# Routing stages of a macaron transformer layer: the order of a chunk's work on five engines

### What does this kernel compute?

```python
x = x + 0.5 * ffn(layernorm(x), w_router, b_router, w1, b1, w2, b2)
x = x + attn(layernorm(x), sin, cos, w_qkv, b_qkv, w_proj, b_proj)   # ends with out @ w_proj + b_proj
x = x + 0.5 * ffn(layernorm(x), w_router, b_router, w1, b1, w2, b2)

def ffn(x, ...):                          # 8 experts, top 2, capacity 1.25 * n / e
    gates = softmax(x @ w_router + b_router)
    topv, topi = top_k(gates, 2)
    pos = cumsum(one_hot(topi))[...] - 1  # a token's place in its expert's queue
    keep = pos < cap
    buf = zeros((e, cap, d)).at[e_flat, posc].add(where(keep, x[tok], 0))
    h = gelu(einsum('ecd,edf->ecf', buf, w1) + b1)
    out = einsum('ecf,efd->ecd', h, w2) + b2
    ...                                   # gathered back, weighted by the gates
```

### What does the change do?

In both routing stages VectorE's body is put in another order: `choose` of chunk c now stands ahead of `normalise` of chunk c+1, and `place` ahead of `residual` and the statistics of chunk c+2. ScalarE empties the transposes of chunk c+1 after the exponential and the row copy of chunk c. GpSimd's `norm_rstd` of chunk c+2 stands between the two halves (first choice, second choice) of chunk c's indirect DMAs. In TensorE's body `prefix` goes ahead of `norm_turn`, and in routing 1 `attend` is cut in two halves around `prefix`. In routing 1 `divide` works on chunk c+3 at the end of body c in place of chunk c+2 at its start, with one call more in the head.

```diff
@@ -507,11 +507,11 @@
 
                 @block.tensor
                 def _(pe):
-                    def attend(c, q):
+                    def attend(c, q, g):
 
                         pe.wait_ge(o_made, c + 1)
                         wait(pe, x_ready, c)
-                        for j in range(CT):
+                        for j in (2 * g, 2 * g + 1):
                             for k in range(KD):
                                 ins = nc.tensor.matmul(pY[:, j // 2, j % 2, :], onT[q][:, k, j * P:(j + 1) * P], wp[:, k, :],
                                                        start=(k == 0), stop=(k == KD - 1))
@@ -539,8 +539,9 @@
 
                     def head():
                         if project:
-                            attend(0, 0)
-                            attend(1, 1)
+                            for c in range(2):
+                                for g in range(2):
+                                    attend(c, c, g)
                         else:
                             start.tensor(pe)
                         norm_turn(pe, nb, 0, 0)
@@ -550,11 +551,12 @@
                         for q in range(2):
                             c = 2 * i + q
                             if project and not last:
-                                attend(c + 2, q)
+                                attend(c + 2, q, 0)
+                            prefix(c, q)
+                            if project and not last:
+                                attend(c + 2, q, 1)
                             if not (last and q):
                                 norm_turn(pe, nb, c + 1, 1 - q)
-                            prefix(c, q)
-                            if not (last and q):
                                 score(c + 1, 1 - q)
                     pair_loop(pe, None, head, body, NCH // 2)
                     if not project:
@@ -569,14 +571,14 @@
                     def body(i, last):
                         for q in range(2):
                             c = 2 * i + q
-                            if not (last and q):
-                                evacuate(c + 1, 1 - q)
                             act.wait_ge(less_made, c + 1)
                             nc.scalar.activation(ex[q][:], less[q][:], ACT.Exp).then_inc(exped, 1)
                             act.wait_ge(nb.normed, c + 1)
                             wait(act, scattered[q], 128 * i)
                             nc.scalar.activation(rows[q][:, :, :, 0:D], nb.xn[q][:].unsqueeze(1).to_broadcast([P, 2, CT, D]),
                                                  ACT.Copy).then_inc(row_copied, 1)
+                            if not (last and q):
+                                evacuate(c + 1, 1 - q)
 
                     def head():
                         if not project:
@@ -588,20 +590,21 @@
 
                 @block.gpsimd
                 def _(pool):
-                    def scatter(c, q):
-                        pool.wait_ge(routed, c + 1)
-                        hold(pool, row_copied, c + 1, passed[1])
-                        for k in range(2):
-                            for j in range(CT):
-                                nc.gpsimd.indirect_dma_start(
-                                    out=slots, out_offset=bass.IndirectOffsetOnAxis(ap=dest[q][:, k, j:j + 1], axis=0),
-                                    in_=rows[q][:, k, j, :], in_offset=None).then_inc(scattered[q], 16)
+                    def scatter(c, q, k):
+                        if k == 0:
+                            pool.wait_ge(routed, c + 1)
+                            hold(pool, row_copied, c + 1, passed[1])
+                        for j in range(CT):
+                            nc.gpsimd.indirect_dma_start(
+                                out=slots, out_offset=bass.IndirectOffsetOnAxis(ap=dest[q][:, k, j:j + 1], axis=0),
+                                in_=rows[q][:, k, j, :], in_offset=None).then_inc(scattered[q], 16)
 
                     def body(i, last):
                         for q in range(2):
+                            scatter(2 * i + q, q, 0)
                             if not last:
                                 norm_rstd(pool, nb, 2 * i + q + 2, q)
-                            scatter(2 * i + q, q)
+                            scatter(2 * i + q, q, 1)
 
                     def head():
                         if not project:
@@ -722,6 +725,8 @@
                         residual(1, 1, 0)
                         normalise(0, 0)
                         norm_stats(nb, steps, 1, 1)
+                        if project:
+                            divide(2, 0, 1)
                         if not project:
                             dve.wait_ge(consts, CONSTS)
                             dve.wait_ge(start.first_loaded, 48)
@@ -729,18 +734,18 @@
                     def body(i, last):
                         for q in range(2):
                             c = 2 * i + q
-                            if project and not last:
-                                divide(c + 2, q, i + 1)
+                            choose(c, q)
                             if not (last and q):
                                 normalise(c + 1, 1 - q)
-                            choose(c, q)
+                            place(c, q, i)
                             if not last:
                                 residual(c + 2, q, i + 1)
                                 norm_stats(nb, steps, c + 2, q)
-                            place(c, q, i)
                             if project and isinstance(i, int) and c == 0:
                                 dve.wait_ge(den_loaded, 16)
                                 nc.vector.reciprocal(den[:], den[:]).then_inc(den_inv, 1)
+                            if project and c + 3 < NCH:
+                                divide(c + 3, 1 - q, (c + 3) // 2)
                     pair_loop(dve, steps, head, body, NCH // 2)
                     if not project:
                         tables.vector(dve)
```

### What does the profiler show before the change?

The page is one execution under the profiler, slowest core; times in us unless marked ns, Lnnn a source line. Parts: engine busy times, 40 slices in busy tenths (PEclk is TensorE's granted clock), DMA queues, the critical chain, the costliest instruction groups (busy, mean ns, idle before and its releaser), DMA issues. The chain is left out here.

```text
span 2337.1 us, 41805 instructions
## 1 busy us (share of the span) xinstructions
PE 2088.2 (89%) x16881; PEld 1172.9 (50%) x16881; DVE 1940.8 (83%) x3710; ACT 1324.1 (57%) x1453; POOL 547.9 (23%) x596
## 2 busy tenths in 40 slices
PE   4569996968999999999999999999999985639998
PEld 3469995533333333333333333333333334539998
DVE  5657774968999999999999999999999916737775
ACT  2323331210777777777777777777777781223332
POOL 5745554861000000000000000000000003635554
PEclk9979998985999999999999999999999997769999
DMA  7624445343000000010010000000001013514442
GB/s 252 221 64 122 120 120 128 135 158 89 6 33 21 23 34 28 16 35 33 9 38 33 13 31 33 24 19 33 30 14 39 9 42 119 174 65 113 112 110 56
DMA packets 99299, 161.01 MB, mean 69 GB/s; under 512 B 15524, under 2 KB 70116, under 8 KB 95972
## 3 DMA queue, kind: packets, MB, share of 16 engines
q1 hardware_dynamic: 78980, 124.35, 15.9%
q0 software_dynamic: 17664, 27.41, 6.0%
q10 hardware_dynamic: 2464, 6.60, 0.7%
HBM read 94.15 MB, written 67.85 MB: 69 GB/s over the span
## 5 line engine op out<-in xcount | busy, mean ns | idle before, releaser
L1387 DVE TENSOR_REDUCE mx<-pM 128x1 f32<-128x512 f32 x2032 | 1275.1, 683 | 43.8 <-PE pM L981 43.1
L1374 ACT ACTIVATE big<-pS 128x1024 f32<-128x1024 f32 x1024 | 1048.9, 1025 | 330.6 <-PE pS L1306 323.3
L1322 PE MATMUL pOv<-big,vh 128*32 128x256 f32 x8192 | 658.4, 393 | 15.8 <-ACT oe L1364 13.0
L981 PE MATMUL pM<-hk,hq 48*128 48x512 f32 x2032 | 590.4, 510 | 11.5 <-DVE mx L1387 3.5
L981 PEld LDWEIGHTS pM<-hk,hq 48*128 48x128 f32 x2032 | 237.8, 187 | 463.3 <-DVE mx L1387 442.0
L1306 PE MATMUL pS<-hq,hk 50*128 50x512 f32 x2048 | 459.7, 404 | 2.3 <-DMA hq<-mt 2.3
L1322 PEld LDWEIGHTS pOv<-big,vh 128*32 128x32 f32 x8192 | 162.7, 108 | 391.8 <-issue 212.2
L1442 POOL CAST mp<-mx 128x16 fp32r<-128x16 f32 x32 | 6.3, 197 | 1296.1 <-DVE mx L1395 1296.1
L871 ACT ACTIVATE hfe<-pHe,b1ce 128x640 f32<-128x640 f32 x128 | 101.9, 796 | 268.3 <-issue 195.7
L1306 PEld LDWEIGHTS pS<-hq,hk 50*128 50x128 f32 x2048 | 224.4, 188 | 19.7 <-issue 19.3
L596 POOL DMA_INDIRECT slots<-rowsr,destr x128 | 128.3, 1002 | 49.1 <-issue 37.6
(11 more groups left out here) (160 smaller groups left out, 2675.8 us busy)
## 6 DMA issues: line engine op xcount, KB each, us to landing
W<-L_ffn_w SPq DMA_DIRECT2D x32, 1024.0 KB, 8.4
XEe<-slots SPq DMA_DIRECT2D x16, 645.0 KB, 4.4
qk_parts<-spl SPq DMA_DIRECT2D x16, 512.0 KB, 2.8
qk_parts<-W SPq DMA_DIRECT2D x16, 512.0 KB, 2.8
hq<-qk_parts SPq DMA_DIRECT2D x32, 256.0 KB
hk<-qk_parts SPq DMA_DIRECT2D x32, 256.0 KB
attn<-oe SPq DMA_DIRECT2D x64, 128.0 KB
slots<-empty ACTq DMA_DIRECT2D x8, 645.0 KB, 10.8
```

The costliest lines, as they stand in the source:

```text
L981: return nc.tensor.matmul(bank, q[r:r + QROWS, t * P:(t + 1) * P], k[r:r + QROWS, j * CHUNK:(j + 1) * CHUNK], start=True, stop=True)
L1322: ins = nc.tensor.matmul(pO[32 * j:32 * (j + 1), cols], vh[r // 2][:, u, e, :], pt[u % RING][:, g, e, cols], start=(u == 0 and part == 0), ...
L1374: nc.scalar.activation(pt[u % RING][:, g], pS[:, g], ACT.Exp, scale=DH ** -0.5).then_inc(exped, 1)
L1387: nc.vector.tensor_reduce(out=mx4[q][:, s:s + 1], in_=pM[:, bank[s], :], axis=AX.X, op=ALU.max).then_inc(m_reduced, 1)
```

### How fast was the old version?

| what | us |
|---|---|
| measured, median of 3 runs | 2341.17 |
| the profiled execution's own time | 2338.97 |
| its span in the profile | 2337.1 |
| VectorE busy over the span | 1940.8 (83%) |
| GpSimd busy over the span | 547.9 (23%) |
| routing 0: first indirect DMA of rows issued at, last at | 30.39, 119.10 |
| routing 0: first load of experts 0 at | 127.64 |
| routing 1: first VectorE instruction at | 1934.97 |
| routing 1: first indirect DMA of rows issued at, last at | 1966.61, 2066.02 |
| routing 1: first load of experts 1 at | 2074.61 |

### What was predicted before the run?

The prediction took GpSimd to bound routing 0 and SyncE's loads and stores to bound routing 1; 1.5 us more in the first and 4 us less in the second gave 2338.7 us, range 2333.5 to 2343.5.

### Faster or slower?

The edit hardly moved the run time (-0.25%).

The changed kernel takes 2336.32 us (median of 20 runs) against 2342.07 us of the kernel before (20 runs beside it): a ratio of 0.9975 with a 95% interval of 0.9965 to 0.9984. That is 5.75 us less; by the interval, 3.7 to 8.2 us. The prediction was 2338.7 us, 2.5 us less than before, with a range of 2333.5 to 2343.5.

What follows compares the result with a forecast made beforehand.

Steps and rivals of the forecast that it cites:

- Routing 1, about 4 us sooner: Routing 1: SyncE's stores and loads set about 14 us a chunk; only the end gains, last DMAs about 4 us sooner.
- Routing 0, 1.5 us more: Routing 0: GpSimd sets 11.54 us a chunk; one more inverse deviation inside the run of DMAs adds about 1.5 us.
- The sum, 2.5 us less: Whole kernel: 1.5 us more in routing 0 and 4 us less in routing 1, giving 2338.7 us.
- within 0.2%: Whole kernel: time stays within 0.2% of the kernel before, chance 0.61; faster by over 0.2% had 0.27.
- The slower outcome that it named: Routing 0: VectorE's round exceeds GpSimd's 11.54 us by 0.7 us, routing 1 gains nothing: about 2347 us; chance 0.12.

### Why was the prediction right about routing 1 and low in its sum?

**The main cause.** In routing 1 the rows of the last chunks go out sooner, because place (VectorE's step that computes a chunk's slots and gates) no longer stands behind the residual and the statistics of the chunk two further on. From the last division to the end of the sixth chunk's place it took 13.27 us before and 8.05 us after. With the old order put back in that one chunk alone, routing 1 took 139.63 us, as long as before the change (139.64 us, against 135.93 us with it). These 3.7 us are the part of the 5.75 us for which a cause is shown.

The sixth chunk's place would not have been enough by itself. GpSimd's timeline, before:

```profile
2023.44 1.24 POOL L596 DMA_INDIRECT slots<-rowsr,destr  x1 [1.98 <-DVE rowsr L706]
...
2036.79 1.11 POOL L596 DMA_INDIRECT slots<-rowsr,destr  x1 [1.83 <-DVE rowsr L706]
```

and after:

```profile
2020.33 0.96 POOL L598 DMA_INDIRECT slots<-rowsr,destr  x1 [4.60 <-DVE rowsr L709]
...
2032.99 0.96 POOL L598 DMA_INDIRECT slots<-rowsr,destr  x1 [0.50 <-issue]
...
2037.77 0.27 POOL L369 TENSOR_SCALAR ver<-mvr 128x4 f32<-128x4 f32 x1
...
2039.38 1.09 POOL L598 DMA_INDIRECT slots<-rowsr,destr  x1 [0.20 <-issue]
...
2063.54 0.96 POOL L598 DMA_INDIRECT slots<-rowsr,destr  x1 [0.30 <-issue]
```

The first two of these lines in either kernel are the first DMAs of the fifth and the sixth chunk. Before, GpSimd waited only 1.83 us for the sixth chunk's place, so that place alone, had it come earlier, could have gained at most that. But the fifth chunk's DMAs also start sooner in the stage, 84.4 us after its first instruction (2020.33 - 1935.93) where it was 88.5 us (2023.44 - 1934.97). From 2020.33 to the last DMA at 2063.54 GpSimd is never idle for more than 0.50 us, so behind the fifth chunk's place no result of VectorE or TensorE that came sooner could have brought the end forward by more than a few tenths of a microsecond. This is read from the lines; no run put back the fifth chunk alone.

**Routing 1, about 4 us sooner: right, 3.7 us.** The pace up to the last division was said to be SyncE's, which waits for each store to land before it issues the next loads. The last division came 87.5 us into the stage before and 88.0 us after, although the new order leaves VectorE less to wait for: the waits for the projection in the chunks' bodies went (7.7 us, of 13 us in the stage), and waits for loads took their place (9.2 us in four, where 4.3 us stood in two). With the wait for each store taken away routing 1 became 4.6 us shorter in the changed kernel and 3.4 us in the old one. Behind the last division the prediction took 5.5 us off for residual and statistics and put 1.5 us on for one more inverse deviation among the last DMAs. 5.2 us were saved; the sixth chunk's DMAs start 4.8 us sooner in the stage, and the inverse deviation takes 1.6 us from its start to the next DMA (2037.77 to 2039.38). The last DMA starts 3.4 us sooner in the stage.

**Routing 0, 1.5 us more: the added work was there, but the stage as a whole grew less.** That GpSimd sets the pace, 11.54 us a chunk, was right: it is 11.55 us after, and in the changed kernel GpSimd never waits for VectorE within this run of DMAs. One more inverse deviation now lies in it and was taken to lengthen the stage by its own 1.5 us. The profiled pair doesn't show this: the stage took 127.64 us before and 127.26 us after. But in that profile of the old kernel GpSimd waited 0.89 us for a row copy at 99.32. Without the wait for the stores of routing 1, which leaves routing 0 as it is, the old kernel has no such wait, and from the first to the last DMA it took 87.58 us; the changed kernel took 88.97 us, and 88.80 us without the stores' waits: 1.2 to 1.4 us more. Against that the first DMA started 0.1 to 0.5 us sooner (29.87 to 30.28 in four profiles, for 30.39), which the prediction left out. The whole stage, over all profiles with the one or the other form of routing 0, is 126.25 and 127.64 us before, and 127.26, 127.34, 128.17 and 128.30 us after, on the mean 0.8 us more. With two profiles of the old form that differ by 1.4 us, this mean is uncertain.

**The sum, 2.5 us less: low.** The medians differ by 5.75 us, with an interval from 3.7 to 8.2 us; the stages that the change touches account for 4.1 us in the profiled pair (3.7 and 0.4). That lies in the interval, near its lower end; with routing 0's mean over all profiles it would be 2.9 us, just below it. The forecast "within 0.2%" as the likeliest was wrong by a hair: 0.25% was measured. What the rest is stays open. The profiles don't show it in the routing stages, and it need not be the change's: experts 0, the projections and attention, whose code is the same in all eight profiled kernels, took from 1807.3 to 1818.5 us together, and the same 14416 matmuls in them kept TensorE busy for 1713.4 us in the shortest and 1724.6 us in the longest. The whole time goes with the clock that TensorE was granted: the 20 executions of the changed kernel run from 2327.69 us at a mean granted clock of 0.950 to 2347.47 us at 0.941. Their mean is 0.947; the old kernel, in two other sets of 19 executions, had 0.943 and 0.944. Within each of these three sets, 0.001 of clock goes with about 2 us. So a difference of clock could make up the rest and more, and whether the change has to do with the clock is not shown. A whole time says little about 2 us here; the changed kernel with the old order put back in one chunk shows it too, with routing stages as long as before within 0.6 us and a ratio of 1.0030.

**The slower outcome that it named, a longer round through VectorE in routing 0: it did not come.** The prediction feared a round (normalise, transposes, scores, choose) above GpSimd's 11.54 us. In the changed kernel GpSimd does not wait for it. Two partial forms of the change do make rounds that are too long, but others than I named: four DMAs, the inverse deviation, normalise, place, and the next four DMAs. With the residual and the statistics in that round (the changed kernel with place behind them again) routing 0 took 138.2 us and routing 1 145.8 us; with choose in it (place first and the split DMAs alone in the old kernel) 145.4 and 152.2 us. I had not counted this round at all.

A busy time of GpSimd's DMA must not be read as the transfer. The Trainium skill says in "Perfetto Trace Analysis", section "DMA Instruction — SWDGE (GPSIMD)", that the profiler's end of such an instruction is when the last descriptors are generated, and not when the data has moved. This trace agrees: after the change the last one of routing 0 starts at 118.84 and takes 1.10 us, and the first load of experts 0, which waits for the rows to land, is issued at 127.26, 7.3 us after its end.

### What carries over to other kernels?

Before an order of work is changed, find the round that sets the pace of the stage; here a store's landing did, and a shorter path on another engine gained only behind the last items that passed through it. Where two engines hand small results to and fro in each chunk, write down everything that lies between taking one result and giving the next: with the residual and the statistics inside that stretch both routing stages took about 10 us more, and outside it, as in the change, routing 0 kept its 11.55 us a chunk. Parts of such a change are not to be judged alone. Where untouched stages vary by 11 us, compare the lengths of the touched stages and not the whole time, and look at the granted clock of each execution.

### What I had not expected of the hardware

Taking the stores' wait away from the changed kernel did not let the pace of routing 1 fall to GpSimd's 11.55 us, but to 12.4 us, although in mid-stage GpSimd was never idle for more than 0.31 us: one DMA in each chunk took about 1.8 us, where 0.96 us is usual. It starts while VectorE does a division (an instruction of about 1.2 us that multiplies a 128x1024 tile of sums by one of reciprocals). In the eight profiles 19 DMAs of the two routing stages took 1.79 to 1.97 us; every one of them starts 0.03 to 0.23 us after a division began (2008.17 after 2007.94, for one) and ends 0.82 to 0.85 us after that division's end. Of the DMAs that don't start during a division none took more than 1.41 us. So in these traces a DMA of GpSimd that starts during a division is done 0.8 to 1.0 us later than others. What the two share is not shown.

After GpSimd has waited for place, 0.8 to 1.0 us pass between the end of VectorE's last instruction and the start of the first DMA: 2044.70 to 2045.53 with place behind the residual again, 28.89 to 29.87 at the start of the changed kernel. Between DMAs without such a wait GpSimd is idle for 0.30 us. This is part of the rounds through both engines.

In the changed kernel a store took longer to let the next load go at two of three places: 10.8 and 11.6 us, for 10.2 and 10.1 us before; at the place ahead of these it was 9.4 for 9.8 us. Why is not shown. The one wait for loads that grew to 4.40 us, where the old order had 2.10 us at the same chunk, has two parts of about equal size: VectorE was ready 1.0 us sooner (70.8 us into the stage for 71.8), and the loads were there 1.3 us later (75.2 for 73.9).
